# Attention kernel: a new order of VectorE's list and of the first images' steps, and the low parts of the layer 1 values on VectorE

**Profiler page.** The page is one execution under the profiler, slowest core; times in us unless marked ns, Lnnn a source line. Parts: engine busy times, 40 slices in busy tenths (PEclk is TensorE's granted clock), DMA queues, the critical chain, the costliest instruction groups (busy, mean ns, idle before and its releaser), DMA issues.

```text
span 835.3 us, 9682 instructions
## 1 busy us (share of the span) xinstructions
PE 785.2 (94%) x3756; PEld 639.7 (77%) x3756; DVE 555.3 (66%) x789; ACT 471.0 (56%) x609; POOL 158.1 (19%) x139
## 2 busy tenths in 40 slices
PE   5688899999999989999999999999999999999998
PEld 4567677887787867887788777887678788888786
DVE  5564576878667685676857777586865756375665
ACT  3774763658645575455755566545765457444343
POOL 3600014112110331003310033100421024103300
PEclk9999999999999999999999999999999999999999
DMA  7000001001100011000200011000100001000101
GB/s 226 0 1 1 1 1 50 1 1 52 50 1 1 1 58 44 1 1 1 100 2 1 1 48 53 2 1 1 50 1 1 2 1 50 1 1 1 50 1 51
DMA packets 10365, 18.98 MB, mean 23 GB/s; under 512 B 2128, under 2 KB 3920, under 8 KB 10320
## 3 DMA queue, kind: packets, MB, share of 16 engines
q1 hardware_dynamic: 10320, 18.36, 6.3%
HBM read 9.97 MB, written 8.39 MB: 22 GB/s over the span
## 4 chain that ended last, share of the span: by engine, by line
PE 68%; DVE 20%; ACT 8%; issue 3%; DMA 1%; SPq 0%; ACTq 0%; DVEq 0%
PE ring L515 21%; PE ring L517 20%; PE ring L516 20%; PE ring L525 3%; DVE pt_lo L937 2%; ACT prob L734 2%; DVE neg_raw L922 2%; DVE x_lo L852 2%; DVE bn L980 2%; PE ring L535 2%; DVE h_lo L860 2%; DVE res L973 2%; DVE neg_max L920 2%; ACT ring L755 1%; DVE pt_lo L940 1%
## 5 line engine op out<-in xcount | busy, mean ns | idle before, releaser
L515 PE MATMUL ring<-pt_hi,v_hi 128*128 128x512 f32 x512 | 203.5, 398 | 3.0 <-issue 2.0
L517 PE MATMUL ring<-pt_hi,v_lo 128*128 128x512 f32 x512 | 201.3, 393 | 0.0
L516 PE MATMUL ring<-pt_lo,v_hi 128*128 128x512 f32 x512 | 201.1, 393 | 0.0
L734 ACT ACTIVATE prob<-ring,neg_max 128x1024 f32<-128x1024 f32 x64 | 71.5, 1118 | 178.3 <-DVE neg_max L923 178.3
L922 DVE TENSOR_REDUCE neg_raw<-ring 128x1 f32<-128x1024 f32 x64 | 77.9, 1217 | 88.1 <-PE ring L517 88.1
L457 POOL TENSOR_TENSOR v_lo<-v_f,v_hi 128x512 fp32r<-128x512 f32 x32 | 42.9, 1341 | 431.4 <-ACT v_hi L772 431.4
L515 PEld LDWEIGHTS ring<-pt_hi,v_hi 128*128 128x128 f32 x512 | 96.6, 189 | 26.4 <-issue 5.9
L517 PEld LDWEIGHTS ring<-pt_hi,v_lo 128*128 128x128 f32 x512 | 96.6, 189 | 21.0
L516 PEld LDWEIGHTS ring<-pt_lo,v_hi 128*128 128x128 f32 x512 | 96.7, 189 | 18.3
L515 PE MATMUL ring<-h_hi,query_hi 128*128 128x512 f32 x256 | 100.9, 394 | 4.9 <-DVE spread L958 4.6
L937 DVE TENSOR_TENSOR pt_lo<-prob,pt_hi 128x1024 fp32r<-128x1024 f32 x64 | 83.3, 1302 | 31.6 <-ACT pt_hi L745 31.3
(11 more groups left out here) (117 smaller groups left out, 1222.6 us busy)
## 6 DMA issues: line engine op xcount, KB each, us to landing
out_y<-res SPq DMA_DIRECT2D x32, 256.0 KB, 2.1
x_in<-in_x SPq DMA_DIRECT2D x7, 1024.0 KB, 4.8
x_in<-in_x SPq DMA_DIRECT2D x2, 512.0 KB, 5.2
h_f<-in_wv_t SPq DMA_DIRECT2D x1, 256.0 KB, 5.2
res<-in_wq SPq DMA_DIRECT2D x1, 256.0 KB, 6.5
res<-in_wk SPq DMA_DIRECT2D x1, 256.0 KB, 6.8
res<-in_wv SPq DMA_DIRECT2D x1, 256.0 KB, 7.2
res<-in_wp_t SPq DMA_DIRECT2D x1, 256.0 KB, 7.0
```

Of the source, the lines that this page charges most:

```text
L515: mm(out, w_hi, m_hi, start=first, stop=False)
L516: mm(out, w_hi, m_lo, start=False, stop=False)
L517: return mm(out, w_lo, m_hi, start=False, stop=last)
L734: activation(prob[:, p % PROBS], ring[:, slot], ACT.Exp, bias=neg_max[:, k % 2:k % 2 + 1], accum_out=row_sum[:, k % 2:k % 2 + 1]).then_inc ...
```

**Old kernel.**

| | us |
|---|---|
| time, median of 3 | 841.65 (836.8 to 841.92) |
| the profiled execution's own time | 837.13 |
| its span | 835.3 |
| TensorE busy | 785.2 (94%) |
| VectorE busy | 555.3 (66%) |
| ScalarE busy | 471.0 (56%) |
| GpSimd busy | 158.1 (19%) |

**Task.**

```python
# layer 0, per image; q and k have 32 rows, v has 256
q = einsum('oc,bcn->bno', Wq, x) + bq
k = einsum('oc,bcn->bon', Wk, x) + bk
v = einsum('oc,bcn->bon', Wv, x) + bv
attn = softmax(einsum('bnc,bcm->bnm', q, k), axis=-1)
x = gamma * einsum('bcj,bij->bci', v, attn) + x
# layer 1; q, k, v have 256 rows
h = group_norm(x, norm_w, norm_b)
attn = softmax(einsum('bct,bcs->bts', q(h), k(h)) / sqrt(256), axis=-1)
y = x + proj(einsum('bcs,bst->bct', v(h), attn))
```

**Patch.**

- The low parts of the layer 1 values (`v1_lo`), 32 subtractions, go from GpSimd to VectorE, each in the step after the one that held the value1 entry.
- In image 0, the weight products stand between the scores; the layer 0 values 0 and 1 are copied by ScalarE into `v1_f` and split by GpSimd from there; the qk projections of image 1 both come ahead of image 0's first keys tile, with x of image 1 split into `h_hi` and `h_lo`; `opening` sets the order of ScalarE and VectorE around the first shift. The copies of the products of weights out of PSUM go from ScalarE to VectorE, those of x of image 2 (high part) to GpSimd.
- The first two images' scores, projections and values stand in other steps; each values phase of layer 0 of the first two images is evacuated at once.
- In every later image the group statistics and the low part of x are taken in two halves in two steps, both norm entries come in one step (before, in two steps) and share one half of a slot, and norm comes behind the tile's own work in VectorE's list. The low part of h of image 0 is taken by VectorE alone.

The diff, cut to its core (the rest adapts waits and counts of semaphores):

```diff
-PLACE = {("qk", 1, 0): 0, ("qk", 1, 1): 3}
+PLACE = {("qk", 1, 0): 2, ("value0", 0, 2): 3, ("bias", 0, 0): 0}
 PLACE.update({("weights", 0, m): 3 for m in range(4)})
+PLACE.update({("keys", 0, k): 0 for k in range(3, TILES)})
+PLACE.update({("scores", 1, k): 1 for k in range(7)})
+PLACE.update({("value0", 1, m): m // 2 for m in range(3)})
 PLACE.update({("value1", IMAGES - 1, m): m for m in (2, 3)})
 PLACE.update({("value1", 0, 0): 2, ("value1", 0, 1): 3, ("value1", 0, 2): 2, ("scores", 2, 5): 3,
               ("value1", 0, 3): 2})
-HOST = {("norm", 0, 0): ("qk", 2, 1), ("norm", 0, 1): ("value0", 2, 0)}
-HOST.update({("norm", i, m): ("value0", i + 1, 2 + m) for i in range(1, IMAGES - 1) for m in range(2)})
-GUEST = {host: guest for guest, host in HOST.items()}
-H_LO_HALVES = (0, IMAGES - 1)
+HOST = {("qk", 1, 1): ("qk", 1, 0), ("value0", 0, 3): ("value0", 0, 2),
+        ("norm", 0, 0): ("qk", 2, 1), ("norm", 0, 1): ("value0", 2, 0)}
+HOST.update({("norm", i, m): ("value0", i + 1, 3) for i in range(1, IMAGES - 1) for m in range(2)})
+GUESTS = {}
+for _guest, _host in HOST.items():
+    GUESTS.setdefault(_host, []).append(_guest)
+H_LO_HALVES = (IMAGES - 1,)
...
-    steps = [Step(slots=(0, 1, 2, 3)) for _ in range(2)]
-    steps += [Step(slots=(0, 1, 2)), Step()]
-    steps[0].sides = tiles("qk", 0, (0, 1)) + tiles("value0", 0, (0, 1))
-    steps[1].late = tiles("scores", 0, (0, 1, 2)) + tiles("value0", 0, (2,))
-    steps[1].late += tiles("scores", 0, (3,)) + tiles("value0", 0, (3,)) + tiles("scores", 0, (4,))
-    for m, k in enumerate((5, 6, 7)):
...
+    start, scores, opening = Step(slots=(0, 1, 2, 3)), Step(slots=(0, 1, 2)), Step()
+    start.sides = tiles("qk", 0, (0, 1)) + tiles("value0", 0, (0, 1))
+    scores.late = tiles("scores", 0, (0, 1, 2))
+    for m in range(4):
+        scores.late += tiles("weights", 0, (m,)) + tiles("scores", 0, (3 + m,))
+    scores.late += tiles("scores", 0, (7,))
+    scores.take_weights = True
+    opening.opening = True
+    opening.sides = tiles("qk", 1, (0, 1)) + tiles("value0", 0, (2,))
+    opening.late = tiles("shift", 0, (0,))
+    steps = [Step(("keys", 0, k), (0, 0, k - 2) if k >= 2 else None) for k in range(TILES)]
+    steps[0].sides = tiles("value0", 0, (3,))
+    steps[0].rest = True
+    steps[1].late = tiles("scores", 1, (0,))
+    for k in range(1, 6):
+        steps[k + 2].early = tiles("scores", 1, (k,))
+    steps[4].sides = tiles("value0", 1, (0,))
+    steps[5].sides = tiles("bias", 0, (0,))
+    steps[6].sides = tiles("value0", 1, (1,))
+    steps[5].x_lo_end, steps[6].x_lo_end = (2, 0), (2, 1)
+    s8, s9, s10 = Step(None, (0, 0, 6)), Step(None, (0, 0, 7)), Step(("keys", 1, 1))
+    s8.early = tiles("scores", 1, (6, 7))
+    s8.early_log = 1
+    s8.late = tiles("value0", 1, (2,))
+    s9.sides = tiles("shift", 1, (0,))
+    s9.late = tiles("keys", 1, (0,))
+    return [start, scores, opening] + steps + [s8, s9, s10]
...
-    s3.split_x_lo = 2
-    s4.statistics = 0
-    s4.sides = tiles("qk", 2, (0,))
-    s5.sides = tiles("qk", 2, (1,)) + tiles("norm", 0, (0,))
-    s6.early = tiles("scores", 2, (0,))
-    s6.sides = tiles("value0", 2, (0,)) + tiles("norm", 0, (1,))
-    s7.hidden = s7.hidden_lo = 0
-    s7.early = tiles("scores", 2, (1,))
-    s7.sides = tiles("value0", 2, (1,))
+    s2.banks_first = 0
+    s2.sides = tiles("value0", 1, (3,))
+    s2.statistics = (0, 0), (0, 1)
+    s3.sides = tiles("qk", 2, (0,))
+    s4.sides = tiles("qk", 2, (1,)) + tiles("norm", 0, (0,))
+    s5.early = tiles("scores", 2, (0,))
+    s5.sides = tiles("value0", 2, (0,)) + tiles("norm", 0, (1,))
+    s6.early = tiles("scores", 2, (1,))
+    s6.sides = tiles("value0", 2, (1,))
+    s6.hidden = s7.hidden_lo = 0
+    s7.early = tiles("scores", 2, (2,))
     e8.banks_first = 4
     e8.sides = tiles("query", 0, (0,))
-    e8.late = tiles("scores", 2, (2,))
+    e8.late = tiles("scores", 2, (3,))
     e9.banks_first = 4
     e9.sides = tiles("query", 0, (1,))
-    e9.late = tiles("scores", 2, (3,))
     e10.sides = tiles("value1", 0, (0,)) + tiles("scores", 2, (4,)) + tiles("value1", 0, (1,))
     ones = [Step(("logits", 0, k), (1, 0, k - 2) if k >= 2 else None) for k in range(TILES)]
     ones[0].late = tiles("value1", 0, (2,)) + tiles("scores", 2, (5,))
     ones[1].late = tiles("value1", 0, (3,))
-    ones[2].statistics = 1
+    ones[2].statistics, ones[3].statistics = ((1, 0),), ((1, 1),)
     ones[3].late = tiles("scores", 2, (6,))
-    ones[4].sides = tiles("value0", 2, (2,)) + tiles("norm", 1, (0,))
+    ones[4].sides = tiles("value0", 2, (2,))
     ones[4].late = tiles("scores", 2, (7,))
     ones[4].log = ones[5].shifts = 2
-    ones[5].sides = tiles("value0", 2, (3,)) + tiles("norm", 1, (1,))
+    ones[5].sides = tiles("value0", 2, (3,)) + tiles("norm", 1, (0,))
+    ones[5].late = tiles("norm", 1, (1,))
     ones[6].sides = tiles("shift", 2, (0,))
-    ones[5].split_x = ones[6].split_x_lo = 3
+    ones[5].split_x, ones[5].x_lo_end, ones[6].x_lo_mid = 3, (3, 0), (3, 1)
...
-        steps[11].statistics = i
-        for m, s in enumerate((12, 13)):
-            steps[s].sides += tiles("norm", i, (m,))
+        steps[11].statistics, steps[12].statistics = ((i, 0),), ((i, 1),)
+        steps[13].sides += tiles("norm", i, (0,))
+        steps[13].late += tiles("norm", i, (1,))
     if has(i + 2):
-        steps[13].split_x, steps[14].split_x_lo = i + 2, i + 2
+        steps[13].split_x, steps[13].x_lo_end, steps[14].x_lo_mid = i + 2, (i + 2, 0), (i + 2, 1)
...
-            if _layer == 0 and STEPS[_n + 1].tile:
+            if _layer == 0 and _image >= 2:
...
+        def x_split(i):
+            return (h_hi, h_lo) if i == 1 else (x_hi, x_lo)
...
-                pool.wait_ge(S["ring_ready"], RING_NO["value0", 0, 3] + 1)
+                hi, lo = x_split(1)
                 for half in range(HALVES):
                     cols = half_cols[half]
-                    G.tensor_copy(x_hi[:, :, cols], x_in[1][:, :, cols]).then_inc(S["x_hi"], 1)
+                    G.tensor_copy(hi[:, :, cols], x_in[1][:, :, cols]).then_inc(S["x_hi"], 1)
                     pool.wait_ge(S["x_hi"], 2 + half + 1)
-                    G.tensor_tensor(x_lo[:, :, cols], x_in[1][:, :, cols], x_hi[:, :, cols].bitcast(F32),
+                    G.tensor_tensor(lo[:, :, cols], x_in[1][:, :, cols], hi[:, :, cols].bitcast(F32),
...
-            def split_value1(i, m):
-                pool.wait_ge(S["v1_hi"], 4 * i + m + 1)
-                two = slice(2 * m, 2 * m + 2)
-                G.tensor_tensor(v1_lo[:, two], v1_f[:, m % 2], v1_hi[:, two].bitcast(F32),
-                                ALU.subtract).then_inc(S["value1_split"], 1)
...
+            def first_values0():
+                for m in range(2):
+                    two = slice(2 * m, 2 * m + 2)
+                    pool.wait_ge(S["value0_taken"], m + 1)
+                    link(G.tensor_copy(v0_hi[:, two], v1_f[:, m]))
+                    G.tensor_tensor(v0_lo[:, two], v1_f[:, m], v0_hi[:, two].bitcast(F32),
+                                    ALU.subtract).then_inc(S["value0_first"], 1)
...
+            first_values0()
+            first_split_x()
+            bias_rows()
             pool.wait_ge(S["x0_loaded"], 16)
             pool.wait_ge(x_loaded[0], x_loads(0))
             residual0(0)
-            first_split_x()
-            bias_rows()
             split_weights()
+            pool.wait_ge(x_loaded[0], x_loads(2))
+            pool.wait_ge(S["ring_ready"], RING_NO["value0", 0, 3] + 1)
+            for half in range(HALVES):
+                G.tensor_copy(x_hi[:, :, half_cols[half]],
+                              x_in[0][:, :, half_cols[half]]).then_inc(S["x_hi"], 1)
...
-                for m in range(4):
-                    split_value1(i, m)
...
+                    if i == 0 and m < 2:
+                        copy(v1_f[:, m], got).then_inc(S["value0_taken"], 1)
+                    else:
+                        copy(v0_hi[:, 2 * m:2 * m + 2], got).then_inc(S["value0_hi"], 1)
...
-            def take_weights():
-                act.wait_ge(S["ring_ready"], RING_NO["weights", 0, 3] + 1)
-                wqq_ps, wpv_ps = weight_places(SLOT["weights", 0, 3])
-                activation(wqq_f, wqq_ps, ACT.Identity, scale=C ** -0.5).then_inc(S["weights_read"], 1)
-                copy(wpv_f, wpv_ps).then_inc(S["weights_read"], 1)
+                    query_part(entry)
+                    key_part(entry)
+            def query_part(entry):
+                _, i, m = entry
+                act.wait_ge(S["ring_ready"], RING_NO[entry] + 1)
+                activation(q4[i % 2][0:64, half_cols[m]], half_place(entry)[0:64], ACT.Identity,
+                           bias=bqk_s[0:64]).then_inc(S["qk_hi"], 1)
+            def key_part(entry):
+                _, i, m = entry
+                activation(k4[i % 2][64:96, half_cols[m]], half_place(entry)[96:128], ACT.Identity,
```

(176 more changed lines are left out.)

21 lines of the change are left out of this document (6 added, 15 removed).

**Forecast.** The prediction took TensorE to bound the kernel, busy for 785.2 of 835.3 us. From 841.65 us it took 8.6 (start's idle time), 2 (clock) and 2 (later images), and added 2.5 (VectorE): 831.5 us, range 821 to 842.

**Effect.** The kernel now needs 3.6% less time.

The changed kernel takes 810.4 us (median of 4, 809.0 to 810.98) against 841.29 us for the kernel before (836.8 to 841.92): a ratio of 0.964, 95% interval 0.961 to 0.968.

The account below looks back on a forecast made before the run.

Parts of the forecast that it names:

- The later images: After the first 130 us: TensorE almost full; halving statistics and low part of x saves some 2 us of 9.6 us waits.
- The wait for q: Later images: TensorE's waits for VectorE's q part, which with those for the group norm total 9.6 us.
- The cost of 22 us more on VectorE: VectorE gets 32 subtractions of 0.69 us each; most land in its slack, so 2.5 us is charged.
- The strongest way to end slower: VectorE's in-order list: all 22 us ahead of work TensorE needs, only 8.6 us saved: 855 us; slower by over 1%: 0.09.
- Freeing GpSimd gives nothing by itself: GpSimd, low parts of layer 1 values: it waited 431 us ahead of these operations, so freeing it gains nothing.
- The start: First 130 us, where TensorE's work waits for ScalarE and VectorE: recover 8.6 us of idle time and 2 us of clock.
- its clock term: First 130 us: granted clocks of 0.93, 0.91 and 0.94 lose another 5 us or so; 2 us recovered.
- The four stretches that the prediction named: First 130 us: TensorE idle 6.5, 4.1, 2.2 and 4.5 us, 17.2 in all; half, 8.6 us, recovered.

**Why the prediction was wrong.**

The prediction named 831.5 us with a range of 821 to 842; 810.4 were measured. Its direction held, its size was a third of the gain.

**The later images were mis-sized; this is the step that failed.** The prediction said that the loss within reach is concentrated in the first 130 us. Of the later images it said that TensorE's waits for VectorE's q part and for the group norm total 9.6 us, and that the halves "should save some 2 us of them". The later images gave 16.8 of the 30.9 us: with the new steps of the first two images alone the kernel took 827.18 us, with everything 810.4. The main cause of the measured gain is that VectorE no longer does work that nobody soon needs ahead of a short result that ScalarE or TensorE waits for. Over four turns (a turn is the stretch of one later image), taking the two halves of x_lo, the low part of x, together again cost 6.0 us; the low parts of the layer 1 values (v_lo) on GpSimd beside that another 4.4; the old places of the group statistics and norm 4.5. Together that is 14.9 of the 15.4 us that the change took out of these turns. The other way round, the kernel before with only the divided x_lo and the new statistics and norm took 825.58 against 840.8 us.

Two errors made the term small. The wait for q was read as a matter of q: the operation that TensorE waited for last is only the end of a chain that began some 10 us earlier, at a maximum taken 2.66 us after its logits were there, with the 3.45 us of x_lo ahead of it. And the 9.6 us were two kinds of wait out of seven. In a steady stretch TensorE's whole idle time is the better measure: 16.9 us from 210 to 790 us, 3.5 in each 100, of which half a microsecond in 100 is left in the changed kernel.

**The cost of 22 us more on VectorE was charged at 2.5 us and is nil.** With v_lo of the changed kernel back on GpSimd it took 809.36 us, and the four turns 383.6 against 383.7 us. The 22 us fell into VectorE's slack. The strongest way to end slower, 855 us, rested on the same 22 us and did not occur. The slack is not there in every order: with x_lo undivided and v_lo on VectorE, TensorE waited 2.2 us in four turns for v_lo behind the late maximum.

**"Freeing GpSimd gives nothing by itself" holds with x_lo in halves and not with x_lo undivided, as in the kernel before.** The prediction argued from GpSimd's 431 us of idle time. That GpSimd has time says nothing of what its operations do to VectorE's. In the kernel before one subtraction of x_lo took 1.22 us in the median and 2.32 us beside GpSimd's v_lo, where the pair took 3.45 us; with v_lo on VectorE the pair took 2.35 us. With x_lo undivided (and all else as changed) the move to VectorE was worth 3.9 us (819.94 against 816.06), with x_lo in halves nothing. The Trainium skill, page "SBUF — State Buffer", section "SBUF: two separate sides", calls the pair of ports that VectorE and GpSimd share an exclusive lock which one side holds for its whole instruction, and which a VectorE operation with two SBUF inputs takes against a GpSimd operation that reads SBUF. By that rule the trace agrees: v_lo was issued at 383.39 us, within the first subtraction of x_lo, and the pair grew by 1.1 us.

**The start was sized well in sum, 10.6 us, but its clock term cannot be read off the rows that it was taken from.** The prediction gave the first 130 us 8.6 us of idle time and 2 us of granted clock. The copy of the shift of the third image came 9.9 us earlier; with the new start alone the kernel gained 9.8 us by the spans of the profiled executions and 13.1 by the medians. The four stretches that the prediction named lost 7.4 us of idle time. Between the two profiled executions the clock gave nothing back: 0.93, 0.91, 1.00 and 0.94 before and 1.00, 0.91, 0.91 and 1.00 after between 40 and 130 us, and 0.91 after against 0.99 before between 20 and 40 us. But the profiled execution of the kernel before was one with a high clock, 0.994 over the span. Of its 14 other executions whose clock is on record, four had 0.992 or 0.993 and took 836.7 to 838.5 us, and ten had 0.983 to 0.990 and took 839.5 to 841.8. None of the 24 executions with the new start was below 0.989, and 23 had 0.991 to 0.994. So in the medians the new start is worth about 3 us more than in the two traces, and that goes with the clock.

What stays open: TensorE's listed waits of a turn fell from 3.44 to 0.47 us, the turn by 3.85. The last 0.9 us show up as TensorE's busy time. An estimate from the rows: without a wait matmuls start 0.23 us apart while each is recorded as 0.39, so every wait also exposes 0.16 us of the matmul ahead of it, and the first one behind it is recorded 0.08 to 0.10 us longer (0.47 us against 0.39, 0.73 against 0.63). Three waits less in a turn would make 0.7 to 0.8 us; no run isolates it. Which of the start's edits carries its 10 us, and how the 4.5 us of statistics and norm split between the halves and the new order, wasn't tried either.

**What to carry to other kernels.**

On an engine that runs its list in order, look for a long operation without an early reader just ahead of a short result that the next engine waits for; cut it in pieces and put them where that engine waits anyway. The wait to look up is that of the middle engine for the late result (here ScalarE's 5.44 us for the maximum), since the bounding engine names only the end of the chain. In a kernel that repeats a turn, size the gain by the bounding engine's whole idle time in one turn times the turns, not by one kind of wait (here 3.5 us of idle time in a turn, and 3.85 gained), and before moving work off an idle engine ask what its operations do to those that run beside them.

**What the runs showed of the hardware.**

The granted clock of the start differs between executions whose instructions there are the same. The kernel before and the variant of it that changed only the later images have one start, but in its profiled execution the first had 0.99 between 20 and 40 us and 0.93 between 40 and 60, and the second this (the last but two column):

```profile
20.00:40.00 20.00, 14.38 (x58) 10.74 (x59) 11.47 (x15) 14.26 (x26) 12.66 (x12) 0.84 0.00 1
40.00:60.00 20.00, 15.95 (x45) 11.71 (x43) 9.80 (x10) 11.37 (x14) 0.00 (x0) 0.65 0.00 0
```

Its second copy of the shift, the last ahead of the changed turns, came at 90.0 us against 85.4, so 4.6 us of a profiled execution go with it. The same shows in this variant's times: 825.4 to 825.9 us in three executions with a granted clock of 0.983 over the span, 820.83 in the one with 0.994. Differences of that size between two starts need the timed rounds; a difference per turn, read behind the start, does not have this noise: the four turns took 383.6 to 383.8 us in three kernels.
